# Banded attention with a small feed-forward network: each head's weighted sum of values computed with both halves of a split value tile as one full-width stationary operand

## The chip, the cores and the metric

The kernel runs on one core of a Trainium2 chip. The metric is the time of one execution on the device in microseconds (us). Five engines take part, each with its own instruction stream that runs strictly in order: PE (TensorE, matrix products into PSUM), DVE (VectorE), ACT (ScalarE), POOL (GpSimd) and SP (SyncE, which here only issues DMAs). They synchronise through semaphores that count up; an instruction may wait until a semaphore has reached a number. PSUM has eight banks of 128 partitions by 512 fp32 numbers, and every product lands in one of them.

## The reference

For each of 8 batches of 1024 rows of 512 numbers:

```
xn = (x - mean(x)) / sqrt(var(x) + 1e-5)
Q, K, V = xn @ Wq + bq, xn @ Wk + bk, xn @ Wv + bv      # 16 heads of 64
S[i, j] = Q[i] . K[j]   if |i - j| <= 64, else 0        # masked to 0, not to -inf
A = softmax(S)                                          # over all 1024 columns
attn = (A @ V, heads side by side) @ Wo + bo
s = xn @ Win + bin;  g = sum_h relu(s * W1[:, h] + b1[:, h]) * W2[:, h] + b2
out = x + attn + (g @ Wout + bout)
```

Outside the band every weight of a row is the same number, so the kernel subtracts it inside the band and adds the mean of V back: the product with V needs only tiles near the diagonal.

## The kernel before, in words

The work is cut into steps. A step is one batch and one pair of heads, so 8 steps (k = 0 to 7) make a batch and 64 make the kernel, with two short ones behind them. In step n PE projects V, Q and K of pair n, computes the scores and the weighted sums of pair j = n-1, and applies the output projection to pair o = n-2. The network of a batch and the layer norm of the next batch are spread over the eight steps. The order of all of it, on every engine, is written out by hand in the `step` functions, one per engine; semaphore waits stand where a bank or buffer is reused.

Precision comes from splitting: a number is kept as a high and a low fp16 part, and a product is taken in three passes (`PASSES`): high x high, high x low, low x high. For this ACT copies a PSUM bank to the high part and DVE subtracts the high part from the same bank to get the low part.

The part that is changed is the product of the softmax weights with V. For a half (512 queries) and a head h of the pair, the normalised weights `probs` are transposed by PE (`transpose_weights(u, c)`, with u = 2 * half + h and c = 0, 1), and split into `pT[h][hi]` by ACT (`weights_high`, line 550) and `pT[h][lo]` by DVE (`weights_low`, line 927). There is one pair of `pT` buffers per head, so the two halves share them. Then PE runs `weigh_values(half)` (line 1249): for 5 key tiles c, 3 passes and 2 heads a matmul whose stationary operand is a 128x64 tile `v[:, tile, h, part]` and whose moving operand is 128 or 256 columns of `pT`. Head 0 writes partitions 0 to 63 of the bank and head 1 partitions 64 to 127. ACT reads the finished bank twice in `weighted_sums(half)`: once into `oT[hi]` in fp16 (line 559) and once into `o_sum` in fp32 (line 563), each with the bias `v_back`, and POOL subtracts (`output_low`, line 378) to get `oT[lo]`. `oT` is the stationary operand of the output projection (`project_out`, line 1198) one step later.

Other names the text uses: `project` (line 1183) is the projection of V, Q or K; `scores` (line 1169) and `mask_scores` (line 852) make the masked scores, and the latter ends in a small `neg_max` (line 859); `add_output` (line 880) adds a projected tile to `acc`; `values_high` and `values_low` (lines 568 and 943) split the transposed V; `v_back` (line 1093) is the last DVE instruction of a step; `hidden` (lines 895, 898) and `relu` (line 516) are the network; `add_biases` (line 385) is a POOL addition of step k = 0 (four of them) and k = 1 (two times two). In the first eight steps the weights are also scaled and split for the first time: ACT line 705 and POOL lines 417 and 419 split Wo, POOL lines 334 and 336 split Wv, Wq, Wk, SP then stores the split weights and loads the next raw ones, ACT squares them (line 432), and PE sums the squares (`sum_step_tops`, line 1120).

## Time and profile before

| | before |
|---|---|
| median of 3 runs | 2234.03 us (2233.51 to 2236.43) |
| profiled execution | 2233.51 us |
| its span, first to last instruction | 2231.8 us |
| PE busy | 2154.3 us (97%) |
| DVE busy | 1832.5 us (82%) |
| ACT busy | 1514.3 us (68%) |
| POOL busy | 917.0 us (41%) |
| mean granted TensorE clock | 0.985 |

Times in the rows are microseconds from the first instruction of the span, unless marked ns. A matmul's shown duration contains its way through the array; how fast matmuls follow one another is read from the difference of their starts. PEld is the loading of the stationary operand, which runs beside PE.

### The profile page before, as it was taken

The numbers are of one execution on the slowest core, as the hardware profiler recorded it, in microseconds if no ns is written. First come the engines' busy times: TensorE is split into PE (matmuls) and PEld (weight loads), VectorE is DVE, ScalarE is ACT, GpSimd is POOL, SyncE is SP. The second block draws the span as 40 slices with busy tenths as digits, with TensorE's granted clock in tenths as the row PEclk, the third lists the DMA queues.
The fourth block names the chain that finished last, engine by engine and source line by source line (L and its number), as shares of the span: only waits on it lengthen the run. The fifth ranks groups of instructions, "written<-read, shape, count | busy, mean of one in ns | idle before, by whom it ended". The sixth has DMA issues, their size and how long they took to land.

```text
span 2231.8 us, 45652 instructions
## 1 busy us (share of the span) xinstructions
PE 2154.3 (97%) x16263; PEld 1310.0 (59%) x16263; DVE 1832.5 (82%) x5062; ACT 1514.3 (68%) x4217; POOL 917.0 (41%) x1313
## 2 busy tenths in 40 slices
PE   6879899999999999999999999999999999999998
PEld 4445565656655666565665666656565666665664
DVE  4667787888788888888888888798878888888877
ACT  4666676777667667676667666676767767667665
POOL 3756644533253342533244343353334334253323
PEclk8889999999999999999999999999999999999999
DMA  3121211301112110221112111031111211021111
GB/s 102 58 85 39 77 35 33 114 29 34 34 48 88 37 39 24 73 76 30 30 30 85 59 39 29 30 109 34 30 38 48 86 39 38 22 76 30 34 34 48
DMA packets 69760, 112.94 MB, mean 51 GB/s; under 512 B 6664, under 2 KB 18976, under 8 KB 69536
## 3 DMA queue, kind: packets, MB, share of 16 engines
q1 hardware_dynamic: 69488, 110.02, 15.7%
q8 instruction: 131, 2.15, 0.4%
q14 instruction: 93, 0.76, 0.1%
q10 hardware_dynamic: 48, 0.01, 0.0%
...
## 4 chain that ended last, share of the span: by engine, by line
PE 82%; DVE 10%; POOL 2%; ACT 2%; DMA 1%; issue 1%; SPq 1%; DVEq 0%; ACTq 0%; POOLq 0%
PE ps L1183 38%; PE ps L1198 13%; PE ps L1236 9%; PE ps L1169 8%; PE ps L1249 8%; PE ps L1226 3%; DVE acc L880 2%; DVE pT_lo L927 2%; DVE probs L852 2%; DMA w_raw<-in_L_attn_Wk 1%; PE ps L1109 1%; PE ps L1220 1%; PE ps L1208 1%; DVE xn L898 1%; DVE v_mean L932 1%
## 5 line engine op out<-in xcount | busy, mean ns | idle before, releaser
L1183 PE MATMUL ps<-xT_hi,w_split 128*128 128x512 f16 x3072 | 986.2, 382 | 17.4 <-POOL w_split L336 15.8
L371 POOL TENSOR_SCALAR probs<-probs,inv_l,neg_e 128x256 f32<-128x256 f32 x1024 | 568.6, 572 | 815.7 <-DVE neg_e L871 815.7
L495 ACT ACTIVATE probs<-probs,neg_max 128x256 f32<-128x256 f32 x1024 | 506.2, 497 | 154.7 <-DVE neg_max L859 154.4
L1183 PE MATMUL ps<-xT_lo,w_split 128*128 128x512 f16 x1536 | 586.8, 382 | 0.0
L1183 PEld LDWEIGHTS ps<-xT_hi,w_split 128*128 128x128 f16 x3072 | 302.7, 99 | 364.0 <-issue 24.3
L852 DVE CUSTOM_DVE_ANT_0 probs<-ps,mask,unit_s 128x256 f32<-128x256 f32 x1024 | 433.7, 480 | 59.6 <-PE ps L1169 56.1
L880 DVE SCALAR_TENSOR_TENSOR acc<-ps,unit_o,acc 128x512 f32<-128x512 f32 x512 | 370.9, 743 | 86.8 <-PE ps L1198 85.7
L550 ACT ACTIVATE pT_hi<-ps 128x512 f16<-128x512 f32 x512 | 276.2, 597 | 189.9 <-PE ps L1249 166.6
L927 DVE TENSOR_TENSOR pT_lo<-ps,pT_hi 128x512 f16<-128x512 f32 x512 | 322.2, 682 | 16.3 <-ACT pT_hi L550 16.1
L1198 PE MATMUL ps<-wo_split,oT_hi 128*128 128x512 f16 x1024 | 309.6, 384 | 11.3 <-DVE top_used L758 4.1
L378 POOL TENSOR_TENSOR oT_lo<-o_sum,oT_hi 128x512 f16<-128x512 f32 x128 | 148.6, 1161 | 410.7 <-ACT o_sum L563 410.7
L1236 PE MATMUL ps<-ident,probs 128*128 128x128 f32 x2048 | 261.2, 275 | 3.7 <-DVE pT_lo L927 2.8
L1236 PEld LDWEIGHTS ps<-ident,probs 128*128 128x128 f32 x2048 | 230.6, 141 | 37.7 <-DVE pT_lo L927 7.8
L1183 PEld LDWEIGHTS ps<-xT_lo,w_split 128*128 128x128 f16 x1536 | 151.4, 99 | 155.4 <-issue 5.8
L1249 PE MATMUL ps<-pT_hi,v 128*64 128x256 f16 (+1 forms) x2560 | 194.1, 254 | 8.6 <-DVE pT_lo L927 8.6
L1198 PE MATMUL ps<-wo_split,oT_lo 128*128 128x512 f16 x512 | 196.8, 384 | 0.0
L495 ACT ACTIVATION_READ_ACCUMULATOR probs<-probs,neg_max 128x1 f32 x1024 | 192.8, 188 | 0.0
L1198 PEld LDWEIGHTS ps<-wo_split,oT_hi 128*128 128x128 f16 x1024 | 95.0, 99 | 124.8 <-DVE pT_lo L927 9.9
L1249 PE MATMUL ps<-pT_lo,v 128*64 128x256 f16 (+1 forms) x1280 | 163.1, 252 | 0.0
L1249 PEld LDWEIGHTS ps<-pT_hi,v 128*64 128x64 f16 x2560 | 133.1, 110 | 47.6 <-issue 24.3
L1169 PE MATMUL ps<-kT_hi,qT_hi 64*128 64x256 f32 x1024 | 156.4, 302 | 1.9 <-DVE v L943 1.6
L943 DVE TENSOR_TENSOR v<-ps,v 128x512 f16<-128x512 f32 x128 | 84.5, 687 | 76.5 <-ACT v L568 76.5
...
## 6 DMA issues: line engine op xcount, KB each, us to landing
...
```

The lines of the kernel that those rows point to most:

```text
L371: pool.tensor_scalar(probs[:, h, t], probs[:, h, t], inv_l[:, c:c + 1], neg_e[:, c:c + 1], ALU.mult, ALU.add).then_inc(normed, 1)
L378: pool.tensor_tensor(oT[lo][:, cols], o_sum[half][:], oT[hi][:, cols], ALU.subtract) \
L495: act.activation(probs[:, h, t], probs[:, h, t], ACT.Exp, bias=neg_max[:, c:c + 1], accum_out=row_sum[:, c:c + 1])
L550: act.activation(pT[u % 2][hi][:, c * LINE:c * LINE + LINE], ps[PT_BANK[u][c]][:], ACT.Copy) \
L852: dve.tensor_tensor_reduce(out=probs[:, h, t], in0=ps[SCORE_BANK[tp][h]][:, i * WIN:i * WIN + WIN], in1=mask[:], scale=unit_s[:, j % PAIRS ...
L880: dve.scalar_tensor_tensor(acc[:, parity, t], ps[OUT_BANK[t]][:], unit_o[:, o % PAIRS:o % PAIRS + 1], acc[:, parity, t], ALU.mult, ALU.add ...
L927: dve.tensor_tensor(pT[u % 2][lo][:, cols], ps[PT_BANK[u][c]][:], pT[u % 2][hi][:, cols], ALU.subtract).then_inc(pT_lo, 1)
L1169: last = pe.matmul(ps[SCORE_BANK[tp][h]][:, i * WIN:i * WIN + WIN], qT[qp][rows, t * P:t * P + P], kT[kp][rows, t * P:t * P + WIN], start= ...
L1183: last = pe.matmul(dst[:], w[wp][:, i, c], xT[xp][:, c, half * LINE:half * LINE + LINE], start=(c == 0 and a == 0), stop=(c == KC - 1 and ...
L1198: last = pe.matmul(ps[OUT_BANK[t]][:], oT[op][:, t * P:t * P + P], wo[wp][:], start=(a == 0), stop=(a == 2))
L1236: last = pe.transpose(ps[PT_BANK[u][c]][:, i % 4 * P:i % 4 * P + P], probs[:, h, t, i % 2 * P:i % 2 * P + P], ident[:])
L1249: last = pe.matmul(ps[PV_BANK[half]][h * D:h * D + D, q0:q0 + (end - first) * P], v[:, (4 * half + c) % T, h, vp], pT[h][pp][:, first * P: ...
```

## The change

The product with V is now done per head: `weigh_values(u)` runs four times a step, not `weigh_values(half)` twice. The stationary operand is `v[:, tile, h]` with both parts, [high | low], 128 columns wide. The moving operand is the high, then the low part of the weights. In a bank of its own, partitions 0 to 63 get high V times the weights and partitions 64 to 127 low V times the weights, so there are two passes where there were three (with a low x low term that was left out before). The two halves of the partitions then have to be added: ACT copies one half (of head 0 the low-V half, of head 1 the high-V half) with scale and bias into `o_part` on the partitions that the head has in `o_sum` (`output_half`), and DVE adds the other half, which lies on those partitions already, (`output_sum`). ACT makes `oT[hi]` from `o_sum` in `output_high`, now after `values_high(1)`; POOL's `output_low` is as it was. The banks are `PV_BANK = (5, 1, 2, 3)`, and PE waits on `o_summed` ahead of what reuses them. Because the heads are separate, `weights_high(2, 0)` waits for the product of head 0 alone, where it waited for both.

```
-        PV_BANK = (5, 3)
+        PV_BANK = (5, 1, 2, 3)
...
                 def weights_high(u, c):
-                    if c == 0 and 2 * j + u // 2 > 0:
-                        act.wait_ge(pv_done, 2 * j + u // 2)
+                    if c == 0 and 4 * j + u - 1 > 0:
+                        act.wait_ge(pv_done, 4 * j + u - 1)
...
-                def weighted_sums(half):
-                    src, cols = ps[PV_BANK[half]], slice(half * LINE, half * LINE + LINE)
-                    act.wait_ge(pv_done, 2 * j + half + 1)
+                def output_half(u):
+
+                    h = u % 2
+                    act.wait_ge(pv_done, 4 * j + u + 1)
+                    if 4 * j + u - 1 > 0:
+                        act.wait_ge(o_summed, 4 * j + u - 1)
                     act.wait_ge(v_back_ready, j + 1)
+                    rows = slice(h * D, h * D + D)
+                    act.activation(o_part[h][rows], ps[PV_BANK[u]][D - h * D:2 * D - h * D], ACT.Identity,
+                                   bias=v_back[rows], scale=1.0 / P_SCALE).then_inc(o_half, 1)
+
+                def output_high(half):
+                    act.wait_ge(o_summed, 4 * j + 2 * half + 2)
                     if T * (j - 1) + 4 * half + 4 > 0:
                         act.wait_ge(out_done, T * (j - 1) + 4 * half + 4)
-                    act.activation(oT[hi][:, cols], src[:], ACT.Identity, bias=v_back[:], scale=1.0 / P_SCALE) \
+                    act.activation(oT[hi][:, half * LINE:half * LINE + LINE], o_sum[half][:], ACT.Copy) \
                         .then_inc(oT_hi, 1)
-                    if 2 * j - 1 + half > 0:
-                        act.wait_ge(oT_lo, 2 * j - 1 + half)
-                    act.activation(o_sum[half][:], src[:], ACT.Identity, bias=v_back[:], scale=1.0 / P_SCALE) \
-                        .then_inc(o_summed, 1)
...
+                def output_sum(u):
+                    h, half = u % 2, u // 2
+                    rows = slice(h * D, h * D + D)
+                    dve.wait_ge(o_half, 4 * j + u + 1)
+                    if h == 0 and 2 * j - 1 + half > 0:
+                        dve.wait_ge(oT_lo, 2 * j - 1 + half)
+                    dve.scalar_tensor_tensor(o_sum[half][rows], ps[PV_BANK[u]][rows], 1.0 / P_SCALE,
+                                             o_part[h][rows], ALU.mult, ALU.add).then_inc(o_summed, 1)
...
-                def weigh_values(half):
-
-                    pe.wait_ge(pT_lo, 8 * j + 4 * half + 4)
+                def weigh_values(u):
+                    half, h = u // 2, u % 2
+                    pe.wait_ge(pT_lo, 8 * j + 2 * u + 2)
                     for c in range(5):
...
-                        for a, (vp, pp) in enumerate(PASSES):
-                            for h in range(2):
-                                last = pe.matmul(ps[PV_BANK[half]][h * D:h * D + D, q0:q0 + (end - first) * P],
-                                                 v[:, (4 * half + c) % T, h, vp], pT[h][pp][:, first * P:end * P],
-                                                 start=(c == 0 and a == 0), stop=(c == 4 and a == 2),
-                                                 skip_group_check=True)
+                        for part in (hi, lo):
+                            last = pe.matmul(ps[PV_BANK[u]][:, q0:q0 + (end - first) * P],
+                                             v[:, (4 * half + c) % T, h].rearrange("p a d -> p (a d)"),
+                                             pT[h][part][:, first * P:end * P], start=(c == 0 and part == hi),
+                                             stop=(c == 4 and part == lo), skip_group_check=True)
                     last.then_inc(pv_done, 1)
```

How the instructions stand is shown at three places. The first is PE's stream of a step k = 1 from the last transposes of the weights' first half to the output projection. L1249 is `weigh_values`, L1236 `transpose_weights`, L1183 `project`. Before, one half:

```order
L1249 MATMUL ps<-pT_hi,v 64x128 x2
L1249 MATMUL ps<-pT_lo,v 64x128 x2
L1249 MATMUL ps<-pT_hi,v 64x128 x2
L1249 MATMUL ps<-pT_hi,v 64x256 x2
L1249 MATMUL ps<-pT_lo,v 64x256 x2
L1249 MATMUL ps<-pT_hi,v 64x256 x4
```

Now, in the changed kernel, the whole product of one head of the second half (L1277 is `weigh_values`) and the tile of the output projection (L1227) that follows it:

```order
L1277 MATMUL ps<-pT_hi,v 128x128
L1277 MATMUL ps<-pT_lo,v 128x128
L1277 MATMUL ps<-pT_hi,v 128x256
L1277 MATMUL ps<-pT_lo,v 128x256
L1277 MATMUL ps<-pT_hi,v 128x256
L1277 MATMUL ps<-pT_lo,v 128x256
L1277 MATMUL ps<-pT_hi,v 128x256
L1277 MATMUL ps<-pT_lo,v 128x256
L1277 MATMUL ps<-pT_hi,v 128x128
L1277 MATMUL ps<-pT_lo,v 128x128
L1227 MATMUL ps<-wo_split,oT_hi 128x512 x2
L1227 MATMUL ps<-wo_split,oT_lo 128x512
```

The instructions are twice as wide and two thirds as many, and the product of head 0 of the second half stands ahead of the last tile of the output projection, where both heads stood behind it. The second place is DVE's stream at the end of the same step, up to the first instruction of the next. L921 is the low part of K, L880 `add_output(7)`, L898 `hidden`. Before:

```order
L927 TENSOR_TENSOR pT1_lo<-ps3,pT1_hi 128x512 [waits pT_hi]
L898 SCALAR_TENSOR_TENSOR xn<-xn,w2c 128x512 [waits ffn_acc,ffn_relu] x2
L921 SCALAR_TENSOR_TENSOR kT_lo<-ps7,bias_scaled,kT_hi 128x512 [waits qk_hi]
L880 SCALAR_TENSOR_TENSOR acc<-ps0,unit_o,acc 128x512 [waits out_done]
L943 TENSOR_TENSOR v<-ps4,v 128x8x64 [waits v_hi]
L943 TENSOR_TENSOR v<-ps6,v 128x8x64 [waits v_hi]
L1093 TENSOR_TENSOR v_back<-v_new,bias_scaled 128x1 [waits o_summed]
```

Now (L948 is `output_sum`, L910 `hidden`, L933 K, L892 `add_output`, L964 `values_low`):

```order
L939 TENSOR_TENSOR pT1_lo<-ps3,pT1_hi 128x512 [waits pT_hi]
L910 SCALAR_TENSOR_TENSOR xn<-xn,w2c 128x512 [waits ffn_acc,ffn_relu]
L948 SCALAR_TENSOR_TENSOR o_sum0<-ps5,o_part0 64x512 [waits oT_lo,o_half]
L910 SCALAR_TENSOR_TENSOR xn<-xn,w2c 128x512 [waits ffn_acc,ffn_relu]
L948 SCALAR_TENSOR_TENSOR o_sum0<-ps1,o_part1 64x512 [waits o_half]
L933 SCALAR_TENSOR_TENSOR kT_lo<-ps7,bias_scaled,kT_hi 128x512 [waits qk_hi]
L892 SCALAR_TENSOR_TENSOR acc<-ps0,unit_o,acc 128x512 [waits out_done]
L948 SCALAR_TENSOR_TENSOR o_sum1<-ps2,o_part0 64x512 [waits oT_lo,o_half]
L964 TENSOR_TENSOR v<-ps4,v 128x8x64 [waits v_hi]
L948 SCALAR_TENSOR_TENSOR o_sum1<-ps3,o_part1 64x512 [waits o_half]
L964 TENSOR_TENSOR v<-ps6,v 128x8x64 [waits v_hi]
L1122 TENSOR_TENSOR v_back<-v_new,bias_scaled 128x1 [waits o_summed]
```

Four instructions are added between the last low part of the weights and `v_back`. The third place is ACT's stream there. L543 is the high part of K, L516 `relu`, L568 `values_high`. Before:

```order
L543 ACTIVATE kT_hi<-ps7,bias_scaled 128x512 [waits qk_proj]
L559 ACTIVATE oT_hi<-ps3,v_back 128x512 [waits out_done,v_back_ready,pv_done]
L563 ACTIVATE o_sum1<-ps3,v_back 128x512 [waits oT_lo]
L568 ACTIVATE v<-ps4 128x8x64 [waits v_T]
L516 ACTIVATE xn<-xn,b1c,w1c 128x512 [waits ffn_acc]
L568 ACTIVATE v<-ps6 128x8x64 [waits v_T]
```

Now (L561 is `output_half`, L573 `values_high`, L568 `output_high`):

```order
L543 ACTIVATE kT_hi<-ps7,bias_scaled 128x512 [waits qk_proj]
L561 ACTIVATE o_part0<-ps2,v_back 64x512 [waits v_back_ready,o_summed,pv_done]
L573 ACTIVATE v<-ps4 128x8x64 [waits v_T]
L516 ACTIVATE xn<-xn,b1c,w1c 128x512 [waits ffn_acc]
L561 ACTIVATE o_part1<-ps3,v_back 64x512 [waits v_back_ready,o_summed,pv_done]
L573 ACTIVATE v<-ps6 128x8x64 [waits v_T]
L568 ACTIVATE oT_hi<-o_sum0 128x512 [waits out_done,o_summed]
L568 ACTIVATE oT_hi<-o_sum1 128x512 [waits out_done,o_summed]
```

Both instructions that make `oT_hi`, on which POOL's `output_low` waits, now stand at the very end of the step, next to one another.

## Rows read from the trace of the kernel before

**Rows 1.** The page's first lines: span, then busy time of each engine.
```profile
span 2231.8 us, 45652 instructions
PE 2154.3 (97%) x16263; PEld 1310.0 (59%) x16263; DVE 1832.5 (82%) x5062; ACT 1514.3 (68%) x4217; POOL 917.0 (41%) x1313
```
**Rows 2.** Stages (length, busy PE, PEld, DVE, ACT, POOL): k = 1, k = 2, batch, first seven steps.
```profile
908.50:941.10 32.60, 32.12 (x247) 19.08 (x245) 29.68 (x77) 24.21 (x67) 16.00 (x21) 1.00 0.19 65
941.10:972.80 31.70, 31.70 (x247) 19.23 (x245) 28.14 (x77) 22.76 (x65) 12.67 (x20) 1.00 0.30 101
...
sum 265.70, PE 264.49 PEld 161.49 DVE 226.08 ACT 184.35 POOL 101.93; mean PE 33.06 PEld 20.19 DVE 28.26 ACT 23.04 POOL 12.74
...
sum 278.00, PE 244.71 PEld 145.08 DVE 207.30 ACT 187.61 POOL 167.87; mean PE 34.96 PEld 20.73 DVE 29.61 ACT 26.80 POOL 23.98
```
**Rows 3.** Waits of PE: us in total, times, longest us.
```profile
PE ps L1120 <- ACT squares L432: 25.1, 7, 6.6
PE ps L1249 <- DVE pT_lo L927: 8.6, 12, 1.1
```
**Rows 4.** Timeline, PE, one `weigh_values`: start us, us, what, idle before.
```profile
898.66 0.60 PE L1236 MATMUL ps<-ident,probs 128*128 128x128 f32 x4
899.19 0.25 PE L1249 MATMUL ps<-pT_hi,v 128*64 128x128 f16 x2
899.27 0.22 PE L1249 MATMUL ps<-pT_lo,v 128*64 128x128 f16 x2
...
900.48 0.22 PE L1249 MATMUL ps<-pT_hi,v 128*64 128x128 f16 x2
900.63 0.98 PE L1236 MATMUL ps<-ident,probs 128*128 128x128 f32 x7
```
**Rows 5.** Groups by form, weight loads: xcount, busy us, mean ns, idle before.
```profile
L1183 PEld LDWEIGHTS ps<-xT_hi,w_split 128*128 128x128 f16 x3072 | 302.7, 99 | 364.0 <-issue 24.3 <-POOL w_split L336 3.4 <-DVE qT_lo L921 2.1
L1236 PEld LDWEIGHTS ps<-ident,probs 128*128 128x128 f32 x2048 | 230.6, 141 | 37.7 <-DVE pT_lo L927 7.8 <-DVE acc L880 1.0 <-issue 0.6
L1249 PEld LDWEIGHTS ps<-pT_hi,v 128*64 128x64 f16 x2560 | 133.1, 110 | 47.6 <-issue 24.3 <-DVE pT_lo L927 23.1
```
**Rows 6.** Timeline, PE, end of a step k = 0.
```profile
906.12 0.25 PE L1249 MATMUL ps<-pT_hi,v 128*64 128x128 f16 x2 [0.72 <-DVE pT_lo L927]
```
**Rows 7.** Groups by form on DVE, ACT and POOL: xcount, busy us, mean ns.
```profile
L887 DVE SCALAR_TENSOR_TENSOR xn<-ps,win_unit,xn 64x512 f32<-64x512 f32 x16 | 11.9, 744 | 3.7 <-ACT xn L508 3.5
L563 ACT ACTIVATE o_sum<-ps,v_back 128x512 f32<-128x512 f32 x128 | 88.7, 693 | 0.0
L378 POOL TENSOR_TENSOR oT_lo<-o_sum,oT_hi 128x512 f16<-128x512 f32 x128 | 148.6, 1161 | 410.7 <-ACT o_sum L563 410.7
```
**Rows 8.** Timeline, ACT, POOL, SP and PE, from one early step into the next.
```profile
182.84 0.74 ACT L705 ACTIVATE wo_split<-wo_raw,w_scale 128x512 f16<-128x512 f32 x1
...
183.68 1.57 POOL L417 TENSOR_SCALAR wo_raw<-wo_raw,w_scale 128x512 f32<-128x512 f32 x1 [0.38 <-ACT wo_split L705]
...
186.52 0.33 SPq L232 DMA_DIRECT2D wo_kept<-wo_split  x1
...
197.31 0.56 PE L1120 MATMUL ps<-top,ones 128*128 128x4 f32 x2 [3.06 <-ACT squares L432]
```
**Rows 9.** Timeline, DVE, from the end of a step k = 0 into k = 1.
```profile
909.46 0.69 DVE L943 TENSOR_TENSOR v<-ps,v 128x512 f16<-128x512 f32 x1 [2.08 <-ACT v L568]
...
912.19 0.48 DVE L852 CUSTOM_DVE_ANT_0 probs<-ps,mask,unit_s 128x256 f32<-128x256 f32 x1 [0.79 <-PE ps L1169]
```
**Rows 10.** Timeline, POOL and DVE, end of a step k = 5.
```profile
1070.04 1.15 POOL L378 TENSOR_TENSOR oT_lo<-o_sum,oT_hi 128x512 f16<-128x512 f32 x1
...
1070.17 1.04 DVE L1093 TENSOR_TENSOR v_back<-v_new,bias_scaled 128x1 f32<-128x1 f32 x1
```
**Rows 11.** Timeline, POOL, end of a step k = 1.
```profile
939.45 2.95 POOL L385 TENSOR_TENSOR acc<-acc,bias_row 128x512 f32<-128x512 f32 x2
```
**Rows 12.** Timeline, PE, middle of a step k = 1.
```profile
930.46 0.61 PE L1198 MATMUL ps<-wo_split,oT_hi 128*128 128x512 f16 x2 [0.42 <-DVE pT_lo L927]
```

48 lines of the change are left out of this document (37 added, 11 removed).

## The prediction

> **What bounds the kernel now.** I read the page's busy shares first: PE is busy 97% of a span of 2231.8 us, DVE 82% [rows 1]. A share is an average, so the second view is the busy time by stage. A full batch takes 265.70 us and PE works 264.49 of them: outside the first batch nothing but PE sets the time. The first seven steps take 278.00 us with PE busy for 244.71; there something else holds PE for 33.3 us [rows 2]. The third view is the waits of PE: 25.1 us of them are for ACT's squares of the weights, in the first batch, and 8.6 us in 12 waits are for DVE's `pT_lo` ahead of `weigh_values` [rows 3]. So the change is judged by what PE itself needs for the product with V, and then by whether the new work on ACT, DVE and POOL makes PE wait where it now doesn't.
>
> **The PE work, part by part.** The reader is to look at the starts in the timeline of one `weigh_values` [rows 4]. The two heads of a pass go as "x2": one row, one start. Thirty matmuls hold 2 x 3 x 1024 = 6144 columns, yet from the first start at 899.19 to the next kind of work at 900.63 there are 1.44 us. Between the starts 899.27 and 900.48 lie thirteen of the fifteen pairs, 2816 columns of each head, in 1.21 us: 0.43 ns per column of a pair. The 64-wide heads run side by side in the array, and the two half-width matmuls cost what one full-width matmul does. Entering and leaving this form also costs: four transposes that start at 898.66 follow one another by 0.11 us and would be through at 899.10, and `weigh_values` starts at 899.19; the last pair of 128 columns would be through at 900.48 + 0.055 = 900.54, and the next starts at 900.63. That is 0.09 us at each end. One half costs 900.63 - 899.10 = 1.53 us, a step 3.06.
>
> The new form is 128 wide: per head and half ten matmuls with 2 x 1024 = 2048 columns, nothing beside them. At 0.427 ns per column (the mean of the stretch above, 1.21 us over 2816 columns, to the third digit between 0.42 and 0.43) that is 0.874 us, and four of them 3.50 us a step. No change of form is left at their ends. So two passes instead of three is no saving, since three passes of two heads at once are 3 x 1024 column times and two passes of each head alone are 4 x 1024. The saved ends (4 x 0.09) give back part. Difference: +0.44 us a step, times 64 steps = **+28.2 us**.
>
> What this trace does not show is a full-width fp16 weight load in front of a matmul of only 128 columns; 16 of a step's 40 are such. From below, such a matmul costs its columns, 0.055 us. From above, it costs a whole load, 99 ns as shown for full-width fp16 [rows 5], which makes 16 x 0.044 x 64 = +45 us more. But loads overlap: the half-width loads show 110 ns each and follow within a pair of 55 ns, and the transposes' fp32 loads of 141 ns follow every 0.11 us, so about 31 ns of a load lies beside its neighbour. I take 0.055 us, the nearest row in type and moving width, and keep 99 - 31 = 68 ns (+13 us) and 99 ns as the upper ends.
>
> The Trainium skill ("TensorE: Matmul & The Clock Gate", section "Back-to-back issue gap") says that in a real stream of weight load and matmul pairs one of 128 columns takes about 81 ns. As an estimate from that page alone the product would cost 16 x 0.026 x 64 = 27 us more than in my sum. The rows do not settle it for the full-width load, and for 512 columns the same passage says 131 ns, where this case shows 216 ns between starts.
>
> **The other engines.** ACT had four reads of a bank a step at 0.69 us; it gets four of the same kind (the columns count, not the partitions) and two SBUF copies, which I price like a bank read [rows 7]: +1.4 us a step with over 8 us idle in the fullest (24.21 of 32.60 busy [rows 2]): nothing by amount. DVE gets four instructions of the form of line 887, half the partitions, one PSUM and one SBUF input, 0.744 us [rows 7], 0.70 where they overlap: +2.8 us a step. For a mean step (28.26 of 33.2) that fits. In k = 1 DVE has 29.68 + 2.8 = 32.5 us of work in 32.60 [rows 2]: it is full.
>
> Where it lands: at the end of a step, where DVE sat idle 2.08 us and 0.79 us [rows 9]. The waits that PE gets in front of the next scores are for `output_sum(2)` and (3); these end before `values_low(1)`, and PE needs 0.9 us of transposes and 2.6 us of projection after the last `weigh_values` before the scores. So these new waits cost nothing. Without this cover each would cost up to 0.7 us.
>
> *The stall that goes.* At the end of each k = 0 PE waits 0.72 us for `pT_lo` [rows 6]. Now head 0's product and a tile of the output projection (0.87 us) stand ahead of the one that needs the last `pT_lo`. Of the 8.6 us [rows 3] I count **-6 us**.
>
> *The start-up.* There the chain is ACT's split of Wo (182.84), POOL's two instructions for it from 183.68, SP's DMAs from 186.52, then the raw loads and the squares, for which PE waits 3.06 us at 197.31 [rows 8]. SP is a strict queue: all loads of the next pair are behind the storing of Wo. In the new order `output_high(0)` and (1) stand ahead of ACT's split and both `output_low` directly ahead of POOL's part. `output_high(0)` takes about the place that the split has now, so `oT_hi` is there at 183.5, and the two `output_low` (1.16 us each [rows 7]) end at 185.8 instead of 183.3 (183.68 less its 0.38 us idle); POOL starts on Wo 2.1 us later. Five steps have such a wait: 5 x 2 = **+10 us**. The lower bound is 0 (DMA waits absorb it), the upper one 7 x 2.5 = 17.
>
> *POOL against DVE.* When POOL runs a two-input instruction, DVE's instructions with two SBUF inputs stand still: `v_back`, 0.15 us long, took 1.04 us beside an `output_low` [rows 10]. Both `output_low` now fall, back to back, on the last instruction of the step, `v_back`, behind which the next `mask_scores` is queued, and behind that exps and all the rest. In k = 2 to 7 DVE has slack to catch up (more than 1 us a step). In k = 1 it has none, and PE already waits 0.42 us for it in the middle [rows 12]. From k = 0 into 1, `v_back` now ends 0.79 us before 912.19, at 911.4 [rows 9], and stays there: 2.8 us of added work against 2.9 us of idle. `values_high(1)` on ACT ends one `values_low` earlier, at 910.7, `output_high(0)` at 911.2, and the two `output_low` take 911.2 to 913.5, while the scores are ready at 912.2: 0.2 us late if DVE gets in between the two, 1.4 us if it must wait for both. Middle 0.85, times 7 batches = **+6 us**. From k = 1 into 2 the two biases of 2.95 us [rows 11] stand between the two `output_low`, in all 5 us from about 3.4 us into the step (the same reckoning), and `hidden(6)` and `neg_max` read SBUF: 0 to 2.9 us; I take 0.8, nearer to the lower end since DVE's 3.6 us idle of k = 2 (31.70 less 28.14 [rows 2]) stand behind it, times 7 = **+5.6 us**.
>
> The Trainium skill ("SBUF — State Buffer", section "Who interferes with whom") states that DVE with two SBUF inputs and a POOL instruction that reads SBUF exclude one another for a whole instruction, and that one SBUF input never collides. The trace agrees with its 1.04 us [rows 10]. By that rule alone, DVE gets in after the first `output_low`, and the k = 1 term would be 0.2 x 7 = 1.4 us rather than 6.
>
> Sum: 28.2 - 6 + 10 + 6 + 5.6 = 43.8 us. The profiled execution took 2233.51 us (1.7 outside its span), 0.5 below the median of the runs, so 2233.5 + 43.8 = **2277 us**.
>
> **The rivals.**
> - *Only PE's columns count.* All that the other engines do is covered, start-up too: 28.2 - 6 = +22 with up to 5 of small waits 2256 to 2261, middle 2259. For it: PE was never held in steady state but for two short waits a batch. Against: the start-up chain, which is in strict queues.
> - *DVE becomes the bound.* In k = 1 it is full, and what it is late is carried into k = 2 and 3, with a second stretch in k = 0. If each batch loses the upper ends 1.4 + 2.9 and 0.5 more elsewhere, that is 7 x 4.8 = 34 instead of 11.6, with the rest as above: 2299, up to 2310. Against: three quarters of a batch has slack.
> - *Narrow matmuls wait for their weights.* +13 (68 ns) to +45 us (99 ns): 2290 to 2322; by the page's 81 ns it is 2304. For it: nothing shown disproves it. Against: the half-width loads are hidden at 55 ns.
> - *Not slower.* `weights_high(2, 0)` is released by one head's product, 0.87 us after its start and not 1.44, so ACT and DVE run ahead for the rest of the step. This can win back only time in which PE waits: 33.3 us in the first seven steps plus 1.2 us in each of 7 batches = 42. It decides for "not slower" once it recovers 28 of these, and all of it would give 2234 + 28 - 42 = 2220. Against: the start-up wait is on the weights' chain, which moves later, not earlier.
>
> **How the numbers follow.** Forecast as summed 0.55 (own range 2264 to 2290); only PE's columns 0.15; DVE the bound 0.17; narrow matmuls 0.08; not slower 0.05. What a measurement can tell from no change is 0.2%, 4.5 us. The first four cases hold 0.95, all slower by more; 0.01 of it I move to the rest for a part mis-seen, which leaves 0.94. Of the 0.06 half lies within the 0.2% and half is faster. The range leaves out the last case and the extremes of the two slow ones: 2256 to 2308.
>
> **What would show it.** PE: the new matmuls of 256 columns 0.108 us apart, those of 128 columns 0.055 (or 0.07 to 0.10), no gap at their ends, and the step k = 2 at 32.2 us for 31.7 [rows 2]. The wait at the end of k = 0 gone. The waits for ACT's squares up from 25.1 to about 35 us. `v_back` and `neg_max` with durations over 1 us. New PE waits of 0.2 to 1.4 us in k = 1. The prediction is wrong at its root if the steps without a wait are shorter than 31.7 us, or if PE idles in each step.

## The result, and the profile after

The changed kernel takes 2270.28 us (median of 4 runs, 2266.44 to 2275.61); the kernel before took 2235.23 us beside it (4 runs, 2233.51 to 2238.09). The ratio is 1.0157, with a 95% interval of 1.0133 to 1.0181: 35 us slower. The forecast was 2277 us in a range of 2256 to 2308. The profiled execution took 2269.9 us, its span is 36.3 us longer than before, and the mean granted clock is 0.984 for 0.985.

This is the busy line of the page after, for [rows 1], and the two groups that are new (line 561 is ACT's copy of half the partitions, line 948 is DVE's addition):

```profile
PE 2181.4 (96%) x14983; PEld 1347.0 (59%) x14983; DVE 2027.6 (89%) x5318; ACT 1617.1 (71%) x4345; POOL 913.6 (40%) x1313
...
L948 DVE SCALAR_TENSOR_TENSOR o_sum<-ps,o_part 64x512 f32<-64x512 f32 x256 | 175.4, 685 | 8.8 <-ACT o_part L561 4.5
...
L561 ACT ACTIVATE o_part<-ps,v_back 64x512 f32<-64x512 f32 x256 | 175.1, 684 | 18.6 <-DVE o_sum L948 8.5
```

PE has 27.1 us more work and 9 us more idle time. DVE has 195 us more: 175 are the additions, the rest is instructions that stand longer. The additions cost 0.685 us each; the half-height instruction of [rows 7] took 0.744, and the prediction took 0.70. The stages, for [rows 2] (length, busy PE, PEld, DVE, ACT, POOL, clock); the rows are k = 1, 2 and 3, the sum is that of the whole batch:

```profile
925.80:958.90 33.10, 32.51 (x227) 19.63 (x225) 32.52 (x82) 25.60 (x69) 14.31 (x20) 1.00 0.20 65
958.90:991.20 32.30, 32.23 (x226) 19.84 (x224) 31.64 (x81) 24.16 (x67) 14.31 (x20) 1.00 0.29 100
991.20:1023.30 32.10, 32.10 (x227) 19.88 (x225) 31.17 (x83) 23.33 (x65) 11.00 (x18) 1.00 0.20 67
...
sum 268.50, PE 267.77 PEld 166.04 DVE 250.03 ACT 196.92 POOL 101.45; mean PE 33.47 PEld 20.76 DVE 31.25 ACT 24.61 POOL 12.68
```

Almost all of a batch is still PE's own work: 267.77 of 268.50 us. DVE rose from 28.26 to 31.25 us a step, and PE still hardly waits for it. The waits of PE, for [rows 3] (us in total, times, longest):

```profile
PE ps L1149 <- ACT squares L432: 24.7, 7, 7.3
PE ps L1212 <- POOL w_split L337: 17.4, 4, 7.6
PE ps L1227 <- issue: 8.8, 6, 3.1
...
PE ps L1227 <- POOL oT_lo L378: 3.6, 2, 2.8
...
PE ps L1277 <- DVE pT_lo L939: 0.5, 1, 0.5
```

Of the 8.6 us of waits for `pT_lo` ahead of the product 0.5 are left. Two kinds of wait are new, both ahead of the output projection (line 1227), and the forecast names neither: 3.6 us for `oT_lo` in the last steps, and 8.8 us in six waits that this view puts down to "issue". What these six wait for is shown with E9.

All runs were taken apart in one way: a step begins where, in the timeline of PE, the first matmul of the projection starts after the transposes of V. "Start-up" is the time to the start of n = 8, "batch" the mean of five full batches (n = 16 to 55), "tail" the time from the start of n = 63 to the end; k = 0 to 7 are the steps of the batch n = 24 to 31. All in us, of one profiled execution each; between kernels where nothing in the code accounts for it the start-up of a single execution differs by some 3 us (E1 333.1, before 336.4) and the tail by up to 1.7 (E4 73.7, after 72.0).

| kernel | start-up | batch | k=0 | k=1 | k=2 | k=3 to 5 | k=6 | k=7 | tail | span |
|---|---|---|---|---|---|---|---|---|---|---|
| before | 336.4 | 265.65 | 37.80 | 32.57 | 31.73 | 31.73 | 34.17 | 34.19 | 67.0 | 2231.8 |
| after | 347.1 | 268.53 | 37.50 | 33.09 | 32.33 | 32.07 | 34.83 | 34.54 | 72.0 | 2268.1 |
| E1 | 333.1 | 268.32 | 38.02 | 32.90 | 32.16 | 32.07 | 34.52 | 34.53 | 67.9 | 2249.5 |
| E2 | 344.6 | 265.88 | 37.70 | 32.53 | 32.09 | 31.73 | 34.17 | 34.19 | 69.3 | 2245.9 |
| E3 | 345.6 | 267.68 | 37.43 | 32.91 | 32.07 | 32.07 | 34.52 | 34.53 | 68.9 | 2257.2 |
| E4 | 348.7 | 268.33 | 37.43 | 33.04 | 32.26 | 32.08 | 34.83 | 34.54 | 73.7 | 2270.1 |
| E5 | 351.1 | 281.92 | 39.14 | 34.70 | 33.86 | 33.87 | 36.30 | 36.32 | 71.1 | 2364.1 |
| E6 | 335.9 | 264.23 | 37.00 | 31.73 | 31.95 | 31.73 | 34.17 | 34.19 | 68.0 | 2224.5 |
| E7 | 339.3 | 267.41 | 38.01 | 33.54 | 31.67 | 31.77 | 34.10 | 34.76 | 68.0 | 2248.9 |
| E9 | 336.1 | 268.38 | 37.44 | 33.04 | 32.31 | 32.08 | 34.83 | 34.53 | 73.5 | 2258.5 |
| E10 | 332.0 | 267.48 | 37.35 | 32.78 | 32.09 | 32.07 | 34.52 | 34.53 | 68.9 | 2244.6 |
| E11 | 334.9 | 264.02 | 37.00 | 31.72 | 31.73 | 31.73 | 34.17 | 34.19 | 67.2 | 2219.6 |

From before to after: start-up +10.7, the next batch (n = 8 to 15) +4.0, five batches of +2.88 make +14.4, n = 56 to 62 +2.3, tail +5.0; together +36.4 us.

### The profile page after: what moved, and what is told of

Its sections match the earlier page's. It is cut to its first block, busy times and chain, and to the rows that moved or that the text cites. A ratio compares the mean times of both kernels' runs of the same rounds, so it can differ in the third digit from the quotient of the medians.

```text
span 2268.1 us, 43807 instructions
## 1 busy us (share of the span) xinstructions
PE 2181.4 (96%) x14983; PEld 1347.0 (59%) x14983; DVE 2027.6 (89%) x5318; ACT 1617.1 (71%) x4345; POOL 913.6 (40%) x1313
## 4 chain that ended last, share of the span: by engine, by line
PE 78%; DVE 13%; POOL 3%; ACT 2%; issue 2%; DMA 1%; SPq 1%; DVEq 0%; ACTq 0%; POOLq 0%
PE ps L1212 36%; PE ps L1227 13%; PE ps L1277 9%; PE ps L1265 8%; PE ps L1198 7%; DVE probs L864 3%; DVE acc L892 2%; PE ps L1255 2%; DVE pT_lo L939 2%; DMA w_raw<-in_L_attn_Wk 1%; PE ps L1138 1%; PE ps L1237 1%; PE ps L1249 1%; DVE xn L910 1%; DVE o_sum L948 1%
## 5 line engine op out<-in xcount | busy, mean ns | idle before, releaser
L892 DVE SCALAR_TENSOR_TENSOR acc<-ps,unit_o,acc 128x512 f32<-128x512 f32 x512 | 371.0, 743 | 73.8 <-PE ps L1227 72.2
L1227 PE MATMUL ps<-wo_split,oT_hi 128*128 128x512 f16 x1024 | 311.2, 386 | 24.7 <-issue 8.8
L1277 PE MATMUL ps<-pT_hi,v 128*128 128x256 f16 (+1 forms) x1280 | 247.1, 252 | 1.2 <-DVE acc L892 0.6
L1277 PE MATMUL ps<-pT_lo,v 128*128 128x256 f16 (+1 forms) x1280 | 247.0, 252 | 0.0
L1227 PE MATMUL ps<-wo_split,oT_lo 128*128 128x512 f16 x512 | 197.1, 385 | 0.0
L561 ACT ACTIVATE o_part<-ps,v_back 64x512 f32<-64x512 f32 x256 | 175.1, 684 | 18.6 <-DVE o_sum L948 8.5
L948 DVE SCALAR_TENSOR_TENSOR o_sum<-ps,o_part 64x512 f32<-64x512 f32 x256 | 175.4, 685 | 8.8 <-ACT o_part L561 4.5
L1227 PEld LDWEIGHTS ps<-wo_split,oT_hi 128*128 128x128 f16 x1024 | 92.0, 99 | 126.1 <-issue 19.1
```

Of the source, the lines that this page charges most:

```text
L892: dve.scalar_tensor_tensor(acc[:, parity, t], ps[OUT_BANK[t]][:], unit_o[:, o % PAIRS:o % PAIRS + 1], acc[:, parity, t], ALU.mult, ALU.add ...
L948: dve.scalar_tensor_tensor(o_sum[half][rows], ps[PV_BANK[u]][rows], 1.0 / P_SCALE, o_part[h][rows], ALU.mult, ALU.add).then_inc(o_summed, 1)
L1227: last = pe.matmul(ps[OUT_BANK[t]][:], oT[op][:, t * P:t * P + P], wo[wp][:], start=(a == 0), stop=(a == 2))
L1277: last = pe.matmul(ps[PV_BANK[u]][:, q0:q0 + (end - first) * P], v[:, (4 * half + c) % T, h].rearrange("p a d -> p (a d)"), pT[h][part][:, ...
```

## The experiments

**E1, the PE form alone.** Two halves of the array's columns in one matmul, everything else as before. The sum of the two halves of the partitions is left out, as the expectation says.

```
-                        for a, (vp, pp) in enumerate(PASSES):
-                            for h in range(2):
-                                last = pe.matmul(ps[PV_BANK[half]][h * D:h * D + D, ...
+                        for h in range(2):
+                            for part in (hi, lo):
+                                last = pe.matmul(ps[PV_BANK[half]][:, ...
+                                                 v[:, (4 * half + c) % T, h].rearrange("p a d -> p (a d)"),
```

> The kernel before with PE's part alone: weigh_values(half) runs the 20 full-width matmuls of the new form into its one bank (both heads on top of one another, so the product with V is not the reference's); banks, waits, ACT, DVE and POOL as before. Theory (PE's columns set the loss): steps without a wait go from 31.73 to 32.07 us as in the changed kernel, 64 x 0.34 = +22 us, so 2256 to 2258; a full batch 265.65 + 2.7 = 268.4 less what the waits at the end of k = 0 give back; the start-up and the last two steps stay as before. Rival (the new work on DVE and ACT makes the loss): PE's form costs little by itself, the time stays within 5 us of 2235.

Measured: 2251.75 us, ratio 1.0078 [1.0063, 1.0093]: +17 us, where 2256 to 2258 was expected. Steps without a wait (k = 3 to 5) go from 31.73 to 32.07 us, the same as in the changed kernel. So the whole of +0.34 us in such a step is PE's, and ACT, DVE and POOL have no part in it. The 5 us that are missing are missing in the first batches: at the start of step n = 16, behind 15 products of the new form, this kernel is 1.1 us later than the one before and not 15 x 0.34 = 5. PE waits for the split weights there, and longer work of its own may go into these waits; that is argued and not shown, and 3 us is also what two start-ups differ by.

Where the 0.34 comes from stands in the timeline of PE. Before, one half in a step k = 3 (start, length, what):

```profile
995.49 0.60 PE L1236 MATMUL ps<-ident,probs 128*128 128x128 f32 x4
996.02 0.25 PE L1249 MATMUL ps<-pT_hi,v 128*64 128x128 f16 x2
...
997.46 1.53 PE L1236 MATMUL ps<-ident,probs 128*128 128x128 f32 x12
998.83 0.38 PE L1183 MATMUL ps<-xT_hi,w_split 128*128 128x512 f16 x1
```

After, the same place:

```profile
1013.91 0.60 PE L1265 MATMUL ps<-ident,probs 128*128 128x128 f32 x4
1014.35 0.22 PE L1277 MATMUL ps<-pT_hi,v 128*128 128x128 f16 x1
...
1015.12 0.22 PE L1277 MATMUL ps<-pT_hi,v 128*128 128x128 f16 x1
1015.17 0.22 PE L1277 MATMUL ps<-pT_lo,v 128*128 128x128 f16 x1
...
1015.34 0.27 PE L1277 MATMUL ps<-pT_hi,v 128*128 128x256 f16 x1
1015.45 0.27 PE L1277 MATMUL ps<-pT_lo,v 128*128 128x256 f16 x1
...
1016.11 1.48 PE L1265 MATMUL ps<-ident,probs 128*128 128x128 f32 x12
1017.42 0.38 PE L1212 MATMUL ps<-xT_hi,w_split 128*128 128x512 f16 x1
```

Read the starts. The products take 1016.11 - 1014.35 = 1.76 us for 997.46 - 996.02 = 1.44: +0.32. The entry takes 0.44 for 0.53 us: -0.09. The twelve transposes behind take 1016.11 to 1017.42 = 1.31 us for 1.37: -0.06, because the first transpose behind a half-width run takes about 0.055 us longer (why it does is not shown). So +0.17 a half, +0.34 a step. The matmuls of 128 columns start 0.05 to 0.06 us apart and those of 256 columns 0.11: a full-width fp16 weight load is hidden even behind 128 columns.

**E5, the heads apart.** Before, with the loop over the heads outermost: the same matmuls, no longer in pairs.

```
-                    for c in range(5):
...
-                        for a, (vp, pp) in enumerate(PASSES):
-                            for h in range(2):
+                    for h in range(2):
+                        for c in range(5):
...
+                            for a, (vp, pp) in enumerate(PASSES):
```

> The kernel before with the same 60 half-width matmuls a step, but head 0 through all its tiles first and then head 1, so that no neighbour writes the other half of the partitions. Same result. Theory (two heads run side by side in the array, and only for that the old form is cheap): a weigh_values takes 2 x 1.29 = 2.6 us instead of 1.3 between its first and last start, +1.3 us a half, +2.6 a step, 64 steps: +166 us, near 2400, or less where PE waits today. Rival (a half-width matmul costs half whatever stands beside it): no change, 2235.

Measured: 2364.53 us, ratio 1.0588 [1.0564, 1.0613]: +131 us; steps of 33.87 us for 31.73, so +2.14 for the +2.6 expected. The timeline of PE shows both the price and the rest of it (start, length, what):

```profile
1017.28 0.38 PE L1248 MATMUL ps<-pT_hi,v 128*64 128x256 f16 x2
1017.50 0.27 PE L1248 MATMUL ps<-pT_lo,v 128*64 128x256 f16 x1
1017.61 0.38 PE L1248 MATMUL ps<-pT_hi,v 128*64 128x256 f16 x2
...
1017.94 0.27 PE L1248 MATMUL ps<-pT_hi,v 128*64 128x256 f16 x2
1018.05 0.25 PE L1248 MATMUL ps<-pT_hi,v 128*64 128x128 f16 x2
1018.10 0.22 PE L1248 MATMUL ps<-pT_lo,v 128*64 128x128 f16 x1
```

From 1017.28 to 1017.61 three matmuls of 256 columns of one head take 0.33 us, 0.11 each, where before each 0.11 us held a pair. At 1017.94, where head 0 ends and head 1 begins, the two heads lie beside one another again, and that is the part not lost. The heads of the kernel before do run side by side; the change gives this up, and two passes instead of three pay it back only nearly.

**E2, the late `output_high` alone.** Before, with `oT[hi]` made from `o_sum` at the place it has in the change.

```
+                def output_high(half):
+                    act.wait_ge(o_summed, 2 * j + half + 1)
...
+                    act.activation(oT[hi][:, half * LINE:half * LINE + LINE], o_sum[half][:], ACT.Copy) \
+                        .then_inc(oT_hi, 1)
...
                     normalise(b + 1, 4)
+                if attend:
+                    output_high(0)
...
                     normalise(b + 1, 0)
+                if attend:
+                    output_high(1)
```

> The kernel before with one thing of the change: oT_hi is made from o_sum by an ACT copy that stands behind values_high(1), both halves, as in the changed kernel; PE and DVE as before. Theory (the late oT_hi costs in the start-up and at the end, where strict queues wait for it, and nowhere else): +5 to +10 us in the first eight steps, +4 us behind the last full step (PE waits for oT_lo ahead of the output projection with nothing else to do), a full batch within 0.5 us of 265.65; total +9 to +14. Rival (the output path is covered everywhere): within 3 us of before, start-up and end unchanged.

Measured: 2248.04 us, ratio 1.0060 [1.0045, 1.0075]: +13 us. PE's matmuls and DVE's list are as before, so the place of `output_high` alone is worth more than a third of the whole loss: start-up +8.2, k = 2 +0.36 in each batch, tail +2.3 (for the +4 expected).

**E9, Wo ahead of `output_high`.** After, with ACT's and POOL's split of Wo put ahead of `output_high(0)` and `output_low(0)`.

```
+                if attend and n <= PAIRS:
...
+                    act.activation(wo[hi][:], wo_raw[:], ACT.Identity, scale=w_scale[:, j + 2, 3:4]).then_inc(wo_hi, 1)
                 if attend:
                     output_high(0)
```

> The changed kernel with ACT's and POOL's split of Wo in the first eight steps moved ahead of output_high(0) and output_low(0). Theory (in the start-up the late output_low hold up the split of Wo in POOL's queue, SP's DMAs behind it and PE's sums of squares): the first eight steps end near 338 instead of 347 us, -6 to -9 us; batches and end unchanged; 2262. Rival (the start-up grew for another reason, DVE's 2.7 us a step more): no change beyond 2 us.

Measured: 2259.99 us, ratio 1.0115 [1.0096, 1.0134] for the 1.0157 of the change: it gives back 9.4 us (0.42% of 2235). Start-up falls from 347.1 to 336.1 us, more than the 6 to 9 expected, and the batches stay.

What PE waits for in the start-up of the changed kernel is seen by holding the timeline of POOL against that of PE. The low part of Wo, in step n = 6:

```profile
276.29 1.16 POOL L419 TENSOR_TENSOR wo_split<-wo_raw,wo_split 128x512 f16<-128x512 f32 x1
...
277.55 1.01 PE L1227 MATMUL ps<-wo_split,oT_hi 128*128 128x512 f16 x2 [3.12 <-issue]
```

POOL ends the low part of Wo at 277.45 and PE starts the output projection, which reads it, at 277.55. The same stands in n = 2, 3, 4, 5 and 9, with waits of 2.50, 1.06, 0.51, 0.52 and 1.09 us; with the 3.12 these are the 8.8 us of "issue" above. The kernel before has one such wait, of 0.44 us. E9 has none; it waits 1.52 and 3.07 us for `oT_lo` there, in n = 2 and 6. So the late `output_low` hold PE up at a place of their own, through POOL's part of the split.

The chain through the DMAs and the squares moves with it. The third wait for squares, after and in E9:

```profile
205.81 0.56 PE L1149 MATMUL ps<-top,ones 128*128 128x4 f32 x2 [3.90 <-ACT squares L432]
...
197.43 0.36 PE L1149 MATMUL ps<-top,ones 128*128 128x4 f32 x2 [1.87 <-ACT squares L432]
```

It ends at 197.31 before [rows 8], at 205.81 after and at 197.43 in E9. In n = 2 to 6 PE still waits 1.6 to 7.3 us for the squares later in the same step, so there it is the chain through the DMAs and the squares that sets the time, and the wait for Wo takes its share of the same delay. That is why the waits for squares don't grow: 24.7 and 8.8 us are 33.5, for 25.1 and 0.4 before, 8 us more.

**E3, `output_high(0)` early.** After, with one line moved up behind `output_half(2)`, where `o_sum` of the first half is long ready.

```
                 if attend:
                     output_half(2)
+                    output_high(0)
...
-                if attend:
-                    output_high(0)
```

> The changed kernel with output_high(0) moved up to stand right behind output_half(2); output_high(1) stays. Theory: in the start-up POOL is through with the first output_low before the second is ready, so its part for Wo starts about 1.2 us earlier in each of five steps: -3 to -6 us there; the end and a full batch (268.5) unchanged within 0.5 us a batch; v_back loses its wait for POOL. Rival (the start-up's extra 10 us come from DMA and the granted clock, not from the queue): no change in the first eight steps beyond 2 us.

Measured: 2261.71 us, ratio 1.0125 [1.0108, 1.0142]: 7 us better than the change, by the two ratios. The gain is not where it was expected. The start-up falls by 1.5 us only (for 3 to 6), which by itself would fit the rival; that the queue is the cause there rests on E9. The batch and the tail, expected to stay, give back 0.85 us a batch and 3.1 us: k = 2 and k = 6 are back to what PE needs (32.07 and 34.52), and k = 1 loses the 0.18 us that the collision had cost it (32.91 = 32.57 + 0.34).

**E4, no additions on DVE.** After, with the four additions left out.

```
-                if attend:
-                    output_sum(0)
...
-                    act.activation(o_part[h][rows], ps[PV_BANK[u]][D - h * D:2 * D - h * D], ACT.Identity,
-                                   bias=v_back[rows], scale=1.0 / P_SCALE).then_inc(o_half, 1)
+                    act.activation(o_sum[u // 2][rows], ps[PV_BANK[u]][D - h * D:2 * D - h * D], ACT.Identity,
+                                   bias=v_back[rows], scale=1.0 / P_SCALE).then_inc(o_summed, 1)
```

> The changed kernel without DVE's output_sum: ACT writes the half with scale and bias straight into o_sum, so the addition of the two halves is left out. PE and POOL have the same work, DVE 2.7 us a step less. Theory (PE's columns, DVE matters little): a full batch falls from 268.5 by the waits of k = 2 and k = 6 alone, 0.6 us, and by up to 0.3 in k = 1, so -4 to -7 us over all; steps k = 3 to 5 stay 32.07. Rival (DVE is the bound): steps k = 1 to 5 shorten by more than 0.3 us each, total back near 2240.

Measured: 2269.82 us, ratio 1.0157 [1.0142, 1.0173], that of the change. The page's busy line of E4:

```profile
PE 2185.6 (96%) x14983; PEld 1347.4 (59%) x14983; DVE 1846.1 (81%) x5062; ACT 1614.9 (71%) x4345; POOL 909.6 (40%) x1313
```

DVE works 181.5 us less and nothing is won; the batch is 0.2 us shorter. I had expected 4 to 7 us: the extra of k = 2 and k = 6, and some of k = 1, in which DVE is full. The extra of k = 2 and k = 6 stays (32.26 and 34.83 us). This miss shows that the extra does not come from how much DVE has to do; that it comes from when `output_low` runs is shown by E3. DVE at 89% is not the bound of the changed kernel.

**E6 and E11, POOL's biases elsewhere.** Before, with three of the four `add_biases` of a batch moved. They stood behind `normalise_weights(1)` in k = 0 (two) and ahead of it, in the middle of the step, in k = 1 (one); the fourth, at the end of k = 1 [rows 11], stays where it is. E11 spreads them:

```
+                if k in (0, 1) and proj and b > 0:
+                    add_biases(2 * k)
                 if attend:
                     normalise_weights(0)
...
-                if k == 1 and proj and b > 0:
-                    add_biases(2)
...
+                if n == 0:
+                    add_biases(0)
                 if k == 0 and proj:
-                    add_biases(0)
                     add_biases(1)
```

E6 puts one `add_biases(k)` at the start of each of k = 0, 1 and 2 and none late in k = 0.

> The kernel before with POOL's bias additions of batches 1 to 7 moved: one pair at the start of each of k = 0, 1 and 2 instead of two pairs ahead of output_low(0) in k = 0 and one ahead of normalise_weights(1) in k = 1. Theory (DVE's small instructions wait for POOL, and through them PE in k = 0 and 1): v_mean and row_l lose their waits of 2.15 and 1.27 us, k = 0 falls from 37.8 to 37.1 and k = 1 from 32.57 to 32.1, -1.2 us a batch, -8 over all: 2227. Rival (neg_max now collides instead and PE waits elsewhere): batch unchanged at 265.65.

> The kernel before with the bias additions of batches 1 to 7 one pair at the start of k = 0, one pair in k = 0 at its old place, one pair at the start of k = 1, and the last where it was. Theory: v_mean comes after the single pair is through and does not wait, row_l has no POOL beside it, and k = 2 loses the 0.22 us that it had with a pair at its start: k = 0 at 37.0, k = 1 and 2 at 31.73, batch 264.0, 2221 to 2223. Rival (the pair left in k = 0 still holds v_mean): k = 0 stays above 37.3.

Measured: E6 2223.64 us, ratio 0.9958 [0.9942, 0.9974]; E11 2223.02 us, ratio 0.9944 [0.993, 0.9959]. Both beat both kernels. k = 1 falls from 32.57 to 31.72 us and k = 0 from 37.80 to 37.00; E6 pays 0.22 in k = 2, E11 doesn't. The waits of PE in E11, for [rows 3]:

```profile
PE ps L1250 <- DVE pT_lo L928: 3.7, 5, 1.1
```

What stood in the way is in the timelines of POOL and DVE of the kernel before, at the end of k = 0 and in the middle of k = 1:

```profile
897.52 4.96 POOL L385 TENSOR_TENSOR acc<-acc,bias_row 128x512 f32<-128x512 f32 x4
...
900.20 2.31 DVE L932 TENSOR_TENSOR v_mean<-v_sums 128x1 f32<-128x1 f32 x1
...
925.96 2.50 POOL L385 TENSOR_TENSOR acc<-acc,bias_row 128x512 f32<-128x512 f32 x2
...
927.06 1.43 DVE L864 SCALAR_TENSOR_TENSOR row_l<-e,row_sum 128x8 f32<-128x8 f32 x1
```

`v_mean` and `row_l`, which take 0.15 us alone, both stand until the last of POOL's additions is through, at 902.48 and 928.46. Each spans the seam between two additions of some 1.25 us and doesn't get in there. So the two regular waits of the kernel before [rows 6, 12] were not for DVE's amount of work either: they were for small DVE instructions that stood beside POOL's long additions.

**E7, both halves behind one another.** Before, with four pairs of `pT` buffers and the first half's product moved to just ahead of the second's, so that PE goes into the half-width form once a step and not twice. If the gaps at its ends are what PE loses, a step gets shorter.

```
-        pT = [[sb(f"pT{i}_{part}", [P, 2 * LINE], F16) for part in ("hi", "lo")] for i in range(2)]
+        pT = [[sb(f"pT{i}_{part}", [P, 2 * LINE], F16) for part in ("hi", "lo")] for i in range(4)]
...
-                    weigh_values(0)
                     if k == 7 and ln_next:
...
                 if attend:
+                    weigh_values(0)
                     weigh_values(1)
```

> The kernel before with four pairs of pT buffers instead of two and weigh_values(0) moved down to stand directly ahead of weigh_values(1); the matmuls are the same. Theory (each run of half-width matmuls costs 0.09 us on entering, 0.09 on leaving and 0.056 in the transpose behind it): one run a step less, -0.24 to -0.26 us a step, so 31.5 for 31.73, -16 us over all: 2219. Rival (these gaps are waits for semaphores that only move): steps stay at 31.73.

Measured: 2249.98 us, ratio 1.0075 [1.0058, 1.0092]. The step k = 2 is 31.67 us for 31.73, -0.06 and not the -0.25 expected, and k = 0, 1 and 7 get longer. The waits of PE in E7 show new ones:

```profile
PE ps L1235 <- POOL probs L371: 9.2, 9, 1.1
...
PE ps L1235 <- DVE acc L879: 5.7, 11, 1.4
```

The transposes now come earlier than their banks and their input. The timeline of the step k = 2 shows both sides of the account:

```profile
973.01 2.11 PE L1235 MATMUL ps<-ident,probs 128*128 128x128 f32 x16
...
979.68 0.22 PE L1248 MATMUL ps<-pT_lo,v 128*64 128x128 f16 x2
979.74 0.33 PE L1248 MATMUL ps<-pT_hi,v 128*64 128x128 f16 x4
```

Between the two halves, at 979.68 and 979.74, there is no gap left, so the gaps can be saved. But the sixteen transposes take 1.95 us from 973.01 to the next start at 974.96, where 16 x 0.109 would be 1.74: some 0.2 us of the saving goes into one wait for DVE's `add_output`, the second row above. The experiment took away the cover of other waits, and what the change of order is worth without these is not shown.

**E10, the change with every repair.** After, with `output_high(0)` as in E3, Wo ahead of `output_high(1)` and `output_low(1)`, and the biases as in E11.

```
                 if attend:
                     output_half(2)
+                    output_high(0)
...
+                if ffn and k == 2:
+                    relu(11)
+                if ln_next and k == 5:
+                    normalise(b + 1, 0)
+                if attend:
+                    output_high(1)
                 if n == 0:
                     split_high(n + 1, V_)
```

> The changed kernel with the three repairs together: output_high(0) right behind output_half(2), the split of Wo ahead of output_high(1) and output_low(1) in the first eight steps, and POOL's bias additions one pair at the start of k = 0, one at its old place in k = 0, one at the start of k = 1. Theory (what is left of the loss is PE's 64 x 0.34 = 22 us, against a kernel before that has the biases moved too, at 2223): 2243 to 2248; every steady step but k = 0 at 32.07 to 34.53, start-up about 338, batch 266.4 to 266.8. Rival (DVE, 89% busy, is the next bound once POOL is out of its way): steps k = 1 and k = 3 still longer than 32.07 and the time above 2252.

Measured: 2248.04 us, ratio 1.0058 [1.0039, 1.0078]. The time is in the range expected; the batch is not, 267.48 us for 266.4 to 266.8, and the start-up of 332.0 for about 338 makes up for it. Set beside E11, every step is longer by PE's own 0.34 us but k = 1, which is 1.06 longer: 8 x 0.34 + 0.72 = 3.44 us a batch, and 267.48 - 264.02 = 3.46. In that k = 1 the stages of E10 show (length, busy PE, PEld, DVE, ACT, POOL):

```profile
910.10:942.90 32.80, 32.68 (x227) 19.68 (x225) 30.97 (x80) 25.54 (x69) 13.55 (x21) 1.00 0.20 64
```

Over the whole step DVE has 1.8 us to spare, and the waits of PE name nothing. By the starts of PE's matmuls the 0.72 us fall in three places in the middle of the step (0.23, 0.21 and 0.23 us). The first of them, DVE and then PE:

```profile
922.07 0.75 DVE L892 SCALAR_TENSOR_TENSOR acc<-ps,unit_o,acc 128x512 f32<-128x512 f32 x1
922.87 0.60 PE L1227 MATMUL ps<-wo_split,oT_hi 128*128 128x512 f16 x2
```

`add_output` ends on DVE at 922.82 and PE starts at 922.87. At the other two places PE starts 0.05 and 0.07 us behind the end of an `add_output` as well (927.58 and 929.54). The view of waits misses them because the shown duration of the matmul ahead covers most of the delay. DVE has no idle time above 0.15 us from 2.4 to 28.5 us into this step; in E11 it still idles 0.7 us in front of the first scores. So in this one stretch DVE is the bound, as the rival has it, though it is not over the step. No run takes DVE's additions out of E10, so what that would give back is not measured.

Against E11 the kernel is 25 us slower: 64 x 0.34 = 22 us of PE's columns and 7 x 0.72 = 5 us of k = 1, less 3 us of start-up. No repair tried makes the form itself pay.

## Why the prediction was right, and where it was not

The direction, the main term and the size of the whole hold; the rivals don't, as totals: the time is 11 us above "only PE's columns", and 20 below the sum of narrow matmuls at their lowest. Term by term, for the whole kernel:

| term | forecast | measured | from |
|---|---|---|---|
| PE's work | +28.2 | +21.8 | 64 x 0.34 |
| stall of k = 0 | -6 | -4.5 | 7 x 0.64 |
| start-up | +10 | +9.4 | 10.7 + 4.0, less 7 x 0.34 and 2.88 |
| k = 0 into 1 | +6 | +1.3 | 7 x 0.18 |
| k = 1 into 2 | +5.6 | +1.8 | 7 x 0.26 |
| k = 6 | none | +2.2 | 7 x 0.32 |
| tail | none | +4.7 | 5.0 less 0.34 |
| sum | +43.8 | +36.7 | the span: +36.3 |

The split between the first and the third row is a convention: "measured" charges 0.34 us to every step, and E1 shows that the first batches need not pay it. The two rows together are firmer than each.

**PE's work: mechanism right, size off.** The product itself was sized to 0.02 us: 3.50 a step forecast, 1.76 a half measured, 3.52. (The 1.21 us over 2816 columns are 0.430 ns a column, not 0.427 as the prediction has it; with 0.430 it would have been 3.52 too.) The step that failed is the value of the form before. I counted 0.09 us at each end of a half-width run and stopped at the first transpose; the transpose itself is longer by some 0.055 us, twice a step, and it was there to be read in the kernel before: twelve transposes take 1.37 us from 997.46 to 998.83, and 12 x 0.109 would be 1.31. 64 x 0.10 = 6.4 us.

**Narrow matmuls.** They follow one another by 0.055 us, as taken. The Trainium skill ("TensorE: Matmul & The Clock Gate", section "Back-to-back issue gap") has about 81 ns for a matmul of 128 columns in a stream with its weight loads; the timeline after does not agree: 1015.12 and 1015.17 are 50 ns apart, and the step has no room for it. As an estimate from that page, at 81 ns the product of one half would be 8 x 0.026 = 0.2 us longer than the 1.76 it takes.

**The stall of k = 0.** Gone, as forecast. k = 0 is 0.30 shorter though PE has 0.34 more to do in it. E1, with the product's form alone, keeps the wait (38.02 us): it was not the form that removed it but what else the change reorders. That this is the finer order of the heads' products is argued from the order, not tested by itself.

**The start-up: right, but the sign named for it was too narrow.** That the late `output_high` and `output_low` hold up the split of Wo is shown by E2 (+8.2 with the late `output_high` alone) and E9 (-11.0 with Wo ahead of it). The sign was wrong: the waits for squares did not go from 25.1 to 35 us, they are 24.7. What the prediction missed is that PE reads the split Wo itself and so waits for it ahead of the output projection, 8.8 us in six waits. The two kinds together are 8 us more than before, and the waits for squares end 8.5 us later (205.81 for 197.31).

**k = 0 into 1: the collision came, the size was for the wrong case.** The timeline after, of POOL and then of DVE (start, length, what, idle before):

```profile
928.79 2.29 POOL L378 TENSOR_TENSOR oT_lo<-o_sum,oT_hi 128x512 f16<-128x512 f32 x2 [8.72 <-ACT oT_hi L568]
...
928.95 1.02 DVE L1122 TENSOR_TENSOR v_back<-v_new,bias_scaled 128x1 f32<-128x1 f32 x1
929.89 0.47 DVE L864 CUSTOM_DVE_ANT_0 probs<-ps,mask,unit_s 128x256 f32<-128x256 f32 x1
```

`v_back`, which takes 0.15 us alone, takes 1.02 beside two `output_low` that run back to back to 931.08: it ends at 929.97, behind the first and not behind the second. I had 0.2 us for this case, 1.4 for the other, and took the middle; k = 1 is 0.18 longer than its 0.34, and E3, where the first `output_low` is out of the way, doesn't have these 0.18. That DVE gets in after the first instruction is no rule, though: `v_mean` and `row_l` of the kernel before stood until the second of two additions was through, as shown with E11. What decides is not shown, so the 0.2 and the 1.4 were both open when the forecast was made.

The Trainium skill ("SBUF — State Buffer", section "Who interferes with whom") says that a DVE instruction with two SBUF inputs contends with a POOL instruction that reads SBUF, and calls the port pair that they share an exclusive lock. The trace agrees as far as that `v_back` ends only when the first `output_low` has (929.97 and 929.94). The prediction took from the same section that one SBUF input never collides; the section says so outside the two-port modes only, and `neg_max`, with one SBUF input, takes 0.73 us in the next rows where it takes 0.17 alone. In which mode it ran no run shows.

**k = 1 into 2.** The next fence is DVE and then POOL, the same view, at the end of k = 1:

```profile
962.09 1.67 DVE L910 SCALAR_TENSOR_TENSOR xn<-xn,w2c 128x512 f32<-128x512 f32 x1
...
965.41 0.73 DVE L871 TENSOR_SCALAR neg_max<-row_max 128x4 f32<-128x4 f32 x1
...
962.02 1.19 POOL L378 TENSOR_TENSOR oT_lo<-o_sum,oT_hi 128x512 f16<-128x512 f32 x1 [10.53 <-ACT oT_hi L568]
963.17 2.95 POOL L385 TENSOR_TENSOR acc<-acc,bias_row 128x512 f32<-128x512 f32 x2
```

`hidden(6)` (line 910) and `neg_max` stand, as named, and DVE recovers. PE loses 0.26 us, for a forecast of 0.8. E3, which takes the first `output_low` out of this place, brings k = 2 to 32.07, and E2, which has it late without any additions on DVE, has it at +0.36: that the late `output_low` is the cause is shown.

**k = 6, not forecast.** In k = 5 POOL has `inverse_deviation` (line 331) behind `output_low(0)`, and I named nothing queued there. POOL, then DVE:

```profile
1089.87 1.16 POOL L378 TENSOR_TENSOR oT_lo<-o_sum,oT_hi 128x512 f16<-128x512 f32 x1 [11.34 <-ACT oT_hi L568]
1090.99 1.66 POOL L331 TENSOR_TENSOR rstd<-var_eps,minus_half 128x8 f32<-128x8 f32 x1
...
1092.68 0.17 DVE L753 SCALAR_TENSOR_TENSOR shift<-mean_var,rstd 128x8 f32<-128x8 f32 x1 [1.05 <-POOL rstd L331]
```

DVE waits 1.05 us for it and PE then 0.32. In E3 it is gone. The step that failed is the list of what is queued behind the moved instruction on each queue: I had made it for Wo and for the biases, and not for this one. The prediction also held that DVE's slack of over 1 us a step covers k = 2 to 7; here it does not.

**The tail, not forecast.** The prediction puts it at nothing without a word. Everything that hides a late `oT[lo]` is the next step's work, and the last steps have none. PE, then POOL:

```profile
2257.05 1.01 PE L1227 MATMUL ps<-wo_split,oT_hi 128*128 128x512 f16 x2 [2.75 <-POOL oT_lo L378]
...
2255.75 2.41 POOL L378 TENSOR_TENSOR oT_lo<-o_sum,oT_hi 128x512 f16<-128x512 f32 x2 [6.26 <-ACT oT_hi L568]
```

PE idles 2.75 us for it. E2 has +2.3 of the tail's loss and E3 gives 3.1 back.

So the forecast is 7 us too high with larger misses inside: two collisions (8.5 us) and the PE term (6.4) too high, against two terms left out (6.9) and the stall (1.5 less won). The time came nearer than the terms deserve: that is luck.
